# One gather in 64 moved from GpSimd's indirect transfers to plain transfers with register addresses on SyncE

## The edit

The last point of the last chunk of each image, column 63 of `row`, is no longer gathered by GpSimd. SyncE loads its 128 row numbers one by one from the tile into registers, with bounds given, and issues for each a plain transfer of 1 KB into one partition of a new tile `own`. It does the first 64 once the second half of `row` is written and `own` has been weighed, then loads the reference pixels, now a turn further ahead, then does the other 64. VectorE weighs the last chunk in two instructions, of which the first reads `own`, and writes the next image's second half of `row` only when SyncE has issued all. A wait on ScalarE after the loop keeps `xref` until the one extra load has landed.

```diff
+        own = sb("own", [P, 4 * C])
...
+            def fetch_own(k):
+                at = sp.value_load(row[k:k + 1, CHUNKS * POINTS - 1:CHUNKS * POINTS], min_val=0,
+                                   max_val=IMAGES * H * W - 2)
+                return sp.dma_start(own[k:k + 1, :], x_pairs[bass.ds(at, 2), :].rearrange("(a r) c -> a (r c)", a=1)
+                                    ).then_inc(own_in, 16)
+
+            sp.wait_ge(ref_used, PRIME + 1)
+            sp.dma_start(xref[:, :, :, :].rearrange("p k n c -> p (k n c)"), x_ref[1]).then_inc(ref_in, 16)
             with sp.Fori(0, IMAGES) as i:
-                sp.wait_ge(ref_used, i + (PRIME + 1))
+                sp.wait_ge(rows_b, i + (PRIME + 1))
+                sp.wait_ge(weighed, i * CHUNKS + PRIME)
+                sp.sem_inc(sem("own_started"), 1)
+                for k in range(P // 2):
+                    fetch_own(k)
+                sp.wait_ge(ref_used, i + (PRIME + 2))
                 sp.dma_start(xref[:, :, :, :].rearrange("p k n c -> p (k n c)"),
-                             x_ref[bass.ds(i + 1, 1)].rearrange("a p n -> (a p) n")).then_inc(ref_in, 16)
+                             x_ref[bass.ds(i + 2, 1)].rearrange("a p n -> (a p) n")).then_inc(ref_in, 16)
+                for k in range(P // 2, P):
+                    fetch_own(k)
+                sp.sem_inc(own_issued, 1)
...
-                    for n in range(POINTS):
+                    for n in range(POINTS - 1 if c == CHUNKS - 1 else POINTS):
...
-                        used = {(3, 7): issued_a, (7, 7): issued_b}.get((c, n))
+                        used = {(3, 7): issued_a, (7, 6): issued_b}.get((c, n))
...
                     dve.wait_ge(summed, i * CHUNKS + (PRIME + c - 1))
...
+                    if mine < POINTS:
+                        dve.wait_ge(own_in, i * (16 * P) + 16 * P)
+                        dve.tensor_tensor(gathw[:, c % 2, :, mine * C:], own[:, :].rearrange("p (k c) -> p k c", k=4),
+                                          bc(wts[:, c, 4 * mine:4 * mine + 4], C), ALU.mult)
+                    dve.tensor_tensor(gathw[:, c % 2, :, 0:mine * C].rearrange("p k (n c) -> p n k c", n=mine),
...
                         dve.wait_ge(issued_b, i + (PRIME + 1))
+                        dve.wait_ge(own_issued, i + 1)
                         rows_live(1, now)
```

More of the change, by code:

```diff
@@ L194, in build @@
         txt_gathered, rows_txt = sem("txt_gathered"), sem("rows_txt")
+        own_in, own_issued = sem("own_in"), sem("own_issued")
         rows_a, rows_b = sem("rows_a"), sem("rows_b")
@@ L455, in phase3_scalar @@
         def phase3_scalar(act, copy):
+            act.wait_ge(ref_in, 16 * (IMAGES + 2))
+            act.sem_inc(sem("xref_free"), 1)
             act.wait_ge(updated, 1)
@@ L1356, in weigh @@
                 def weigh(c):
-                    if c < RING:
+                    mine = POINTS - 1 if c == CHUNKS - 1 else POINTS
+                    if c % RING == RING - 1:
+                        dve.wait_ge(gathered[c % RING], i * (16 * (2 * POINTS - 1)) + 16 * (POINTS if c < RING else 2 * POINTS - 1))
+                    elif c < RING:
                         dve.wait_ge(gathered[c], i * (2 * 16 * POINTS) + 16 * POINTS)
@@ L1361, in weigh @@
                     dve.wait_ge(summed, i * CHUNKS + (PRIME + c - 1))
-                    dve.tensor_tensor(gathw[:, c % 2, :, :].rearrange("p k (n c) -> p n k c", n=POINTS),
-                                      gath[:, c % RING, :, :].rearrange("p n (k c) -> p n k c", k=4),
-                                      bc(wts[:, c, :].rearrange("p (n k) -> p n k", k=4), C), ALU.mult
+                    if mine < POINTS:
[3 more added lines that the diff above has]
+                    dve.tensor_tensor(gathw[:, c % 2, :, 0:mine * C].rearrange("p k (n c) -> p n k c", n=mine),
+                                      gath[:, c % RING, 0:mine, :].rearrange("p n (k c) -> p n k c", k=4),
+                                      bc(wts[:, c, 0:4 * mine].rearrange("p (n k) -> p n k", k=4), C), ALU.mult
                                       ).then_inc(weighed, 1)
@@ L1467 @@
     corners = np.stack([x[:, y0 + dy, x0 + dx] for dx in (0, 1) for dy in (0, 1)], axis=2)
-    x_ref = np.concatenate([corners, np.zeros_like(corners[:1])]).reshape(IMAGES + 1, P, 4 * COLS)
+    x_ref = np.concatenate([corners, np.zeros_like(corners[:2])]).reshape(IMAGES + 2, P, 4 * COLS)
     eye = np.eye(P, dtype=np.float32)
```

## The computation

```python
def bilinear_sample(fm, pts):            # fm: [B,C,H,W], pts: [B,N,P,2]
    ...
    v00 = gather(y0i, x0i)
    v01 = gather(y0i, x0i + 1)
    v10 = gather(y0i + 1, x0i)
    v11 = gather(y0i + 1, x0i + 1)
    out = v00 * (1 - wx_) * (1 - wy_) + v01 * wx_ * (1 - wy_) + v10 * (1 - wx_) * wy_ + v11 * wx_ * wy_
...
sampled = bilinear_sample(feature_map, sampling_points)      # 8 images x 1024 tokens x 8 points
keys = jnp.einsum('bnpc,dc->bnpd', sampled, W_k)
values = jnp.einsum('bnpc,dc->bnpd', sampled, W_v)
```

## The kernel as it stood

| | |
|---|---|
| runs, us | 908.38, 908.12, 915.03 (median 908.38) |
| the profiled execution, us | 903.81, span 901.9 |
| busy in the span, us | PE 663.7, DVE 681.0, ACT 320.1, POOL 503.5 |
| idle before the gathers, us | 164.3, of which issue 155.8 |
| loop over images | from 29.5 us (first gather) to about 690 us |
| granted TensorE clock | 0.896 on average |

### One profiled run, no edit

How to read it: one execution, slowest core, us unless ns; L and a number is a source line. 1 busy time by engine, 2 the same in 40 slices (tenths; PEclk the granted TensorE clock), 3 DMA queues, 4 the chain that set the end, 5 groups by cost and what they waited for, 6 DMA issues and landing times.

```text
span 901.9 us, 12272 instructions
## 1 busy us (share of the span) xinstructions
PE 663.7 (74%) x3867; PEld 480.0 (53%) x3867; DVE 681.0 (76%) x1489; ACT 320.1 (35%) x828; POOL 503.5 (56%) x526
## 2 busy tenths in 40 slices
PE   3276766776667668667676767776678889999997
PEld 3275655556646556665575657556557544333321
DVE  6588878786888779778878878786889577786632
ACT  1143124223322332241343124223322366575662
POOL 4577777777777777777777777777770000000000
PEclk9998789898799988897988786898889999999997
DMA  6243343334333433433343343333330000456463
GB/s 217 64 153 106 102 142 111 105 101 150 105 103 101 151 105 101 149 105 104 103 151 105 99 138 118 105 101 104 105 103 18 0 1 0 100 126 157 117 155 93
DMA packets 32478, 96.38 MB, mean 107 GB/s; under 512 B 9788, under 2 KB 9868, under 8 KB 31176
## 3 DMA queue, kind: packets, MB, share of 16 engines
q0 software_dynamic: 24896, 67.35, 24.8%
q1 hardware_dynamic: 7344, 28.54, 10.9%
q10 hardware_dynamic: 216, 0.22, 0.1%
HBM read 93.49 MB, written 2.58 MB: 107 GB/s over the span
## 4 chain that ended last, share of the span: by engine, by line
POOL 54%; issue 19%; PE 17%; DVE 7%; DMA 1%; ACT 1%; POOLq 1%; SPq 0%; DVEq 0%; ACTq 0%
POOL gath L695 54%; PE b_aux L428 4%; PE b_kv L399 3%; PE b_v L409 2%; PE b_aux L416 1%; PE b_smp L831 1%; PE b_aux L365 1%; PE b_aux L369 1%; PE b_aux L359 1%; DMA gathw<-rout_out 1%; PE b_aux L766 1%; PE b_aux L362 0%; PE b_smp L409 0%; PE b_aux L384 0%; PE b_aux L745 0%
## 5 line engine op out<-in xcount | busy, mean ns | idle before, releaser
L695 POOL DMA_INDIRECT gath<-x_pairs,row x512 | 493.6, 964 | 164.3 <-issue 155.8
L873 PE MATMUL b_smp<-w_early,gathw 128*128 128x128 f32 x1024 | 174.1, 342 | 162.9 <-DVE gathw L1362 162.9
L873 PEld LDWEIGHTS b_smp<-w_early,gathw 128*128 128x128 f32 x1024 | 155.8, 179 | 194.6 <-DVE gathw L1362 151.3
L1362 DVE TENSOR_TENSOR gathw<-gath,b_w 128x2048 f32<-128x2048 f32 x64 | 146.3, 2286 | 117.2 <-DMA gath<-x_pairs,row 116.6
L927 ACT ACTIVATE smpT<-b_smp 128x512 f32<-128x512 f32 x64 | 38.2, 597 | 280.5 <-PE b_smp L873 280.5
L884 PE MATMUL b_kv<-w_early,smpT 128*128 128x128 f32 x512 | 109.7, 298 | 34.8 <-DVE h_all L1273 24.6
L884 PEld LDWEIGHTS b_kv<-w_early,smpT 128*128 128x128 f32 x512 | 83.9, 205 | 50.7 <-ACT smpT L927 49.9
L1267 DVE TENSOR_REDUCE ho<-av 128x64 f32<-128x512 f32 x66 | 64.8, 982 | 0.0
L428 PE MATMUL b_aux<-gath,w_late 64*64 64x512 f32 x216 | 61.3, 645 | 2.1 <-PE b_aux L428 2.0
L885 PE MATMUL b_v<-w_early,smpT 128*128 128x128 f32 x256 | 54.2, 297 | 0.0
L655 DVE TENSOR_TENSOR gath<-gath,gathw 128x512 f32<-128x512 f32 x54 | 35.2, 686 | 25.1 <-PE b_aux L428 22.1
(11 more groups left out here) (304 smaller groups left out, 1176.4 us busy)
## 6 DMA issues: line engine op xcount, KB each, us to landing
gathw<-rout_out SPq DMA_DIRECT2D x54, 256.0 KB, 5.0
xref<-x_ref SPq DMA_DIRECT2D x9, 1024.0 KB, 4.9
gath<-x_pairs,row POOLq DMA_INDIRECT x512, 2.7
tokens_out<-h_all SPq DMA_DIRECT2D x9, 256.0 KB, 2.1
w_late<-late SPq DMA_DIRECT2D x1, 1897.5 KB, 9.7
w_early<-early SPq DMA_DIRECT2D x1, 616.0 KB, 3.6
rout_out<-xref ACTq DMA_DIRECT2D x9, 24.0 KB
txt_cat<-txt_table,txt_row POOLq DMA_INDIRECT x5, 3.2
```

Of the source, the lines that this page charges most:

```text
L695: pool.indirect_dma_start(dst, None, table, bass.IndirectOffsetOnAxis(ap=index.bitcast(U32), axis=0), engine_sem=index_used).then_inc(done ...
L873: last = pe.matmul(b_smp[:, j * 128:(j + 1) * 128], gathw[:, c % 2, k, j * 128:(j + 1) * 128], ident, is_transpose=True, start=(k == 0), s ...
L1362: dve.tensor_tensor(gathw[:, c % 2, :, :].rearrange("p k (n c) -> p n k c", n=POINTS), gath[:, c % RING, :, :].rearrange("p n (k c) -> p n ...
```

## Measured

Run time went up by 77.6%.

| | before | after |
|---|---|---|
| runs, us | 908.38, 908.12, 915.03 | 1609.37, 1607.79, 1611.37 |
| median, us | 908.38 | 1609.37 |
| profiled span, us | 901.9 | 1607.3 |
| busy, us: PE, DVE, POOL | 663.7, 681.0, 503.5 | 642.1, 679.7, 491.6 |
| last weighing of the loop begins, us | 680.68 | 1381.8 |

The kernel became 1.776 times as long (95% interval 1.766 to 1.7855), 701 us more. No compute engine is busier than before.

A forecast was written before the change was run, and what follows sets the result against it. SyncE was to bound the loop: 84.5 us of rows + 2 landing + 6 writing row numbers = 92.5 us an image, against GpSimd's 80. The last weighing begins at 763 instead of 680.68 us, 82 later: 990 us, range 897 to 1130.

The forecast's parts named there:

- the price of a row: SyncE's serial job in the loop: transfer, checks and register load make 0.66 us a row, 84.5 us an image.
- transfer, move, address operation: Each row on SyncE: plain transfer 0.333 us, move 0.037 and register operation 0.046, priced from the trace before.
- bounds checks: Each row on SyncE: two checks, estimated at a register operation each, 0.09 us in all.
- register load: Each row on SyncE: load from a tile, unpriced, bounded between 0.046 and 0.23 us, estimated at 0.15.
- The loop, 8 us an image beside the rows: Between images: 6 us until row numbers are written, 2 us for the last row to land, added to 84.5.
- The 2 us for the last row to land: Last weighing of each image waits about 2 us for SyncE's last transfer to land.
- The break-even: SyncE's loop is even with GpSimd, which needs 80 us an image, at about 0.56 us a row.
- the slope: Each 0.1 us a row above the break-even adds 13 us an image, 102 us in all.
- The gain from GpSimd, 10 us: Eight gathers fewer at 1.27 us each save 10.1 us if nothing takes their place: 898 us.

## Looking back

### Why the prediction was wrong

The direction was right and the size was not: 990 us was forecast, with 1130 as the upper end, and 1609.37 was measured.

**Main cause.** The time is lost on SyncE, which works off 128 rows an image in strict sequence, each 1.243 us. With the 128 transfers kept, but at fixed addresses and so without loads and checks, the kernel took 897.56 us, ratio 0.9897 to the kernel before; with the loads and checks kept and the 128 transfers replaced by one it took 913.5 us. Each half by itself fits, or nearly fits (a turn of 82.1 us), beside GpSimd's 80 us an image; the two in series don't: a turn of the loop is 169.9 us.

**The step that failed: the price of a row, put at 0.66 us.** It was 1.24 us. The terms, against the trace of the changed kernel:

| term, us a row | forecast | measured |
|---|---|---|
| transfer, move, address operation | 0.42 | 0.32 |
| bounds checks | 0.09 | 0.17 |
| register load | 0.15 | 0.50 |
| gaps between the six instructions | none | 0.25 |
| sum | 0.66 | 1.24 |

The load was the largest error, and it had no row of its own: I had bounded it from above by a small VectorE instruction, 0.23 us. That bound was taken from another engine and another kind of instruction, and nothing made it a bound. The load is 0.27 us where no transfer stands in front of it, and 0.50 us right behind one. The second error was to add up durations as if instructions of a queue followed each other without a gap; six instructions leave 0.25 us, as much as the transfer itself takes. The check is one operation of 0.152 us and an assertion of 0.018, and with its gaps 0.28 us a row: with the check left out the kernel took 1324.75 us. Only the transfer was dearer in the forecast than on the chip.

The Trainium skill has a figure for register loads from device memory, in "Runtime: NRT & Kernel Launch", section "Instruction fetch mechanics": about 200 ns a register, even in bulk. These loads were from an on-chip tile. The trace is above the figure for a single one, 0.27 us or 0.50, and below it for eight registers in one instruction, 0.78 us or 0.10 each. With 0.2 us, an estimate by that page, the forecast row would have been 0.71 us: this figure alone would not have saved the forecast.

**The loop, 8 us an image beside the rows: right in kind.** The prediction said that the row numbers can't be rewritten before the last weighing, and the last weighing can't begin before the last row lands, so rows and tail add up. Measured are 10.8 us a turn beside the rows, of which 7.9 is seen as one chain from the last transfer to the next load. The 2 us for the last row to land came from no row of the trace; it was 1.33 us in this chain and 1.50 an image later. With half of the rows fetched the turn was 89.2 us and the kernel took 965.39 us: cost by the row and a tail explain both.

**The break-even and the slope: near enough.** The prediction put SyncE even with GpSimd at 0.56 us a row. With the loads and checks alone a row was 0.54 to 0.57 us, the turn 82.1 us, and the time 913.5 us, within 1% of the kernel before. With the measured 10.8 us beside the rows in place of 8 it would be 0.54: (80 - 10.8) / 128. The slope, 102 us in all for each 0.1 us a row, gives from the forecast 990 us with the measured 1.243 us in place of 0.656: 990 + 5.87 x 102 = 1589 us, 20 under the measured time; the tail's 2.8 us more in each of 8 turns is 22. So the forecast failed in the main in one number, and the range failed with it, since it allowed a row of at most 0.80 us.

**The gain from GpSimd, 10 us: right.** With the transfers at fixed addresses and no loads the kernel was 10.2 us faster than before (by the interval of the ratio 5.9 to 12.8). In the changed kernel GpSimd waits 607.7 us for VectorE, and the gain is worth nothing.

**The extra wait of the load, not in the prediction.** In groups of eight loads and then eight transfers, with the same instructions in all, the kernel took 1358.81 us, 250 us less than the changed kernel. One load for eight registers made it 1211.71 us. Neither comes near the break-even. An estimate from these rows: the load of eight without the checks would be 0.77 - 0.28 = 0.49 us a row, 63 us, and with what that kernel's turn of 119.9 us has beside its rows, 21.3 us, it makes 84 us a turn, still above GpSimd's. This was not run.

Open is what the load waits for behind a transfer. The runs show that it is paid once behind a run of transfers, and that the bounds check has no part in it, but not which unit holds it.

### What to carry to other kernels

A serial job given to an idle queue has a price per item that is the sum of all its small instructions, the gaps between them included, and it must fit between the moment its input is written and the moment its output is needed, not merely into the turn. Before moving work to SyncE, multiply the items: at 128 items a turn 0.1 us of an item was 13 us a turn and about 100 us of the kernel, so an instruction that no trace has priced deserves a range as wide as its neighbours' total. Where registers must be loaded, load several by one instruction, keep loads away from the transfers that use them, and leave the runtime check out where the values are bounded already.

"DMA: Bandwidth & Descriptors" of the Trainium skill, section "Issuing engines are not separate DMA queues", calls the sequencer's time to start a transfer usually small relative to the transfer. For these 1 KB transfers it wasn't small: 0.32 us of instructions for the transfer itself, and 1.24 us of the queue's time with the load and check of its address, beside 1.33 and 1.50 us from issue to landing where the trace shows it.

### What the runs showed of the hardware

- A register load from an on-chip tile took 0.27 us among loads and register operations, and 0.50 us right behind the issue of a transfer (0.52 and 0.61 behind a run of eight of them). Eight registers from one partition took 0.78 us in one instruction.
- In the rows shown, each instruction of SyncE's queue is followed by 0.03 to 0.05 us in which nothing is shown; with six small instructions that is a fifth of the time.
- The instruction of a transfer with a loaded address took 0.23 us (median) in groups of eight and 0.26 us where each stood behind a load.
- Transfers of 1 KB with fixed addresses were issued every 0.30 us, 1024 in the kernel, and the gathers of GpSimd beside them stayed at their pace (median 0.946 us, 0.949 in the kernel before).
- TensorE's granted clock stood at 0.50, its lower level of 1.2 GHz, in stretches of the changed kernel in which it had nothing to do (480 to 530 us), and its mean fell from 0.896 to 0.715. The part behind the loop, the same work, was 4.3 us longer at a mean clock of 0.93 instead of 0.96; that the clock is the cause wasn't tried.
